# Taking GpSimd's small holding operations out in front of its indirect transfers

**Profiler page.** How to read it: one execution, slowest core, us unless ns; L and a number is a source line. 1 busy time by engine, 2 the same in 40 slices (tenths; PEclk the granted TensorE clock), 3 DMA queues, 4 the chain that set the end, 5 groups by cost and what they waited for, 6 DMA issues and landing times.

```text
span 5347.2 us, 67838 instructions
## 1 busy us (share of the span) xinstructions
PE 3794.3 (71%) x20512; PEld 3209.6 (60%) x20512; DVE 2100.1 (39%) x5406; ACT 1457.7 (27%) x3646; POOL 3824.8 (72%) x4456
## 2 busy tenths in 40 slices
PE   5777777666666666666577764588768868877883
PEld 4566666555555555555455543388658767767773
DVE  7833333444444444443455421133223322312343
ACT  2332111222222222222222200044324424423231
POOL 2226777777777777777777777777777777776677
PEclk8957888666666666666677655599869878987997
DMA  2133333232332333322333323366546646656676
GB/s 79 56 113 108 107 105 98 80 89 84 90 88 86 89 87 87 89 85 77 110 88 92 86 71 90 104 187 188 174 118 196 190 140 186 193 149 185 171 197 172
DMA packets 490706, 639.91 MB, mean 120 GB/s; under 512 B 130760, under 2 KB 400431, under 8 KB 489999
## 3 DMA queue, kind: packets, MB, share of 16 engines
q1 hardware_dynamic: 332684, 365.92, 22.9%
q0 software_dynamic: 157696, 269.98, 18.3%
HBM read 470.37 MB, written 164.69 MB: 119 GB/s over the span
## 4 chain that ended last, share of the span: by engine, by line
POOL 32%; issue 11%; PE 6%; DVE 1%; DMA 1%; ACT 1%; SPq 0%; DVEq 0%; POOLq 0%; ACTq 0%
POOL gathered_rows L708 26%; POOL expert_in_rows L1724 4%; PE bank L1848 3%; PE bank L1833 3%; POOL onehot L1993 2%; DMA gathered_rows<-g_table,idx 1%; PE bank L727 0%; ACT aggT L1884 0%; POOL held L703 0%; DVE aggT L1918 0%; SPq L84 0%; DMA work<-xm_rows 0%; PE bank L1864 0%; DMA expert_out_rows<-aggT 0%; DMA onehot<-expert_out_rows,slots 0%
## 5 line engine op out<-in xcount | busy, mean ns | idle before, releaser
L708 POOL DMA_INDIRECT gathered_rows<-g_table,idx x3328 | 3160.7, 950 | 982.2 <-issue 958.8
L727 PE MATMUL bank<-onehot,gathered_rows 128*128 128x128 f32 x6656 | 1704.5, 365 | 1182.0 <-DMA gathered_rows<-g_table,idx 1169.1
L727 PEld LDWEIGHTS bank<-onehot,gathered_rows 128*128 128x128 f32 x6656 | 1249.1, 241 | 1607.7 <-DMA gathered_rows<-g_table,idx 1048.0
L772 DVE TENSOR_TENSOR aggT<-aggT,bank 128x128 f32 x416 | 119.9, 288 | 1216.9 <-PE bank L727 1198.3
L1833 PE MATMUL bank<-nodes,aggT 128*125 x1920 | 476.0, 392 | 19.6 <-DVE aggT L1918 15.6
L749 DVE TENSOR_TENSOR onehot<-bank,dstT 128x2048 f32<-128x2048 f32 x208 | 474.8, 2283 | 0.4 <-issue 0.4
L1833 PEld LDWEIGHTS bank<-nodes,aggT 128*125 128x125 f32 x1920 | 356.2, 196 | 73.0 <-issue 27.9
L1884 ACT ACTIVATE aggT<-bank,work 128x125 f32<-128x125 f32 x960 | 270.7, 368 | 375.4 <-PE bank L1848 373.7
L1848 PE MATMUL bank<-work,aggT 128*128 128x125 f32 x1920 | 277.3, 306 | 40.7 <-ACT aggT L1884 38.2
L136 ACT ACTIVATE work<-work,eps_ln 125x1 f32<-125x1 f32 x300 | 88.3, 294 | 785.4 <-DVE work L1223 620.5
L1848 PE MATMUL bank<-work,nodes 128*128 128x125 f32 x1920 | 275.6, 305 | 36.9 <-ACT aggT L1884 36.9
(11 more groups left out here) (195 smaller groups left out, 5057.6 us busy)
## 6 DMA issues: line engine op xcount, KB each, us to landing
gathered_rows<-g_table,idx POOLq DMA_INDIRECT x3328, 2.5
aggT<-in_ffn_W SPq DMA_DIRECT2D x97, 512.0 KB, 5.7
nodes<-in_ffn_W SPq DMA_DIRECT2D x88, 512.0 KB
expert_in_rows<-zeros SPq DMA_DIRECT2D x120, 250.0 KB
work<-expert_in_rows SPq DMA_DIRECT2D x120, 224.0 KB
expert_out_rows<-aggT SPq DMA_DIRECT2D x120, 224.0 KB
xnT_tiles<-gathered_rows SPq DMA_DIRECT2D x100, 125.0 KB, 2.1
more<-xnT_tiles SPq DMA_DIRECT2D x100, 125.0 KB
```

Of the source, the lines that this page charges most:

```text
L708: nc.gpsimd.indirect_dma_start(self.rows[:, k, :], None, table, bass.IndirectOffsetOnAxis(ap=idx[par][:, e:e + 1], axis=0)).then_inc(got[k ...
L727: mm = nc.tensor.matmul(window[w][:, 0:G], self.rows[:, k, :], onehot[par][:, e, :], start=(e % WIN == 0), stop=(e % WIN == WIN - 1))
L772: nc.vector.tensor_tensor(at, at, window[w][:, 0:G], ALU.add).then_inc(added, 1)
```

**Timings so far.**

- time, median of 3 runs: 5346.17 us (5340.87 to 5348.09)
- the profiled execution: 5348.96 us, span 5347.2 us
- GpSimd (POOL) busy: 3824.8 us (72%), of which gathers 3160.7 us in 3328 instructions
- TensorE (PE) busy: 3794.3 us (71%)
- VectorE (DVE) busy: 2100.1 us (39%)
- idle time of GpSimd before its gathers: 982.2 us, 958.8 of it put down to "issue"
- share of the chain that ended last: GpSimd 32%, issue 11%, TensorE 6%
- holding operations: 208 in front of gathers, 38.6 us; 50 of combines, 11.4 us; 50 of scatters, 9.5 us

**Task.**

```
edge_index = jnp.stack([src, dst])
xn = _layernorm(x, axis=-1)
x = x + _L0_gnn_ref(xn, W1, b1, W2, b2, edge_index) + _L0_mix_ref(xn[None], ...)[0]
x = x + _L0_ffn_ref(_layernorm(x, axis=-1)[None], Wg, bg, W1, b1, W2, b2)[0]

# each convolution:
msg = h[s] * norm[:, None]                                   # rows gathered by source
out = jax.ops.segment_sum(msg, d, num_segments=num_nodes)    # summed by destination

# the experts:
_, idx = jax.lax.top_k(gate_scores, 2)                       # two experts a node
y = jnp.einsum('teh,ehd->ted', gelu(...), W2) + b2
out = jnp.einsum('ted,te->td', y, mask)
```

**Modification.** The holding operations, their semaphores and the words they write go. The waits for indices, for routes, for the rows to be scattered and for the buffers to be free stay where they were in the program, so that they now stand right in front of an indirect transfer. The loads of the first two tile pairs of `x2` for the combines, which waited for the first and the second holding operation, now both wait for one semaphore that GpSimd counts up when the gathers are summed.

```
-        indexed, held, hot, summed, added, ruled = (...)
+        indexed, hot, summed, added, ruled = (...)
...
                     if live(n, 0, NS):
                         pool.wait_ge(indexed, n + 1)
-                        pool.wait_ge(held, n + 1)
-
-                        nc.gpsimd.tensor_tensor(self.held[:, 0:1], self.held[:, 1:2], self.held[:, 1:2],
-                                                ALU.add).then_inc(held, 1)
                     for e in range(EPT):
...
             def _(dve):
-                dve.sem_inc(held, 1)
...
 class Scatters: def pool(...)
         pool.wait_ge(self.routes.routed, part + 1)
         pool.wait_ge(self.x_in[b], m // 2 * 32 + 32)
-        pool.wait_ge(self.held, m + 1)
-        nc.gpsimd.tensor_tensor(self.word[:, 0:1], self.word[:, 1:2], self.word[:, 1:2], ALU.add).then_inc(self.held, 1)
         for h in range(2):
...
-    def pool_start(self, pool):
-        self.k.nc.gpsimd.memset(self.word, 0.0).then_inc(self.held, 1)
...
 class Combines: def sp(...)
             else:
-                sp.wait_ge(self.held, m + 2)
+                sp.wait_ge(self.started, 1)
...
 class Combines: def pool(...)
         if m == 0:
             pool.wait_ge(summed, k.NS * 2 + 2)
+            pool.sem_inc(self.started, 1)
         if m > 1:
             pool.wait_ge(self.done, m - 1)
         self.experts.wait_part(pool, part)
-        pool.wait_ge(self.held, m + 1)
-        nc.gpsimd.tensor_tensor(self.word[:, 0:1], self.word[:, 1:2], self.word[:, 1:2], ALU.add).then_inc(self.held, 1)
         for h in range(2):
```

More of the change, by code:

```diff
@@ L682, in aggregate @@
         got = [self.sem(f"{name}_row{k}") for k in range(SL)]
-        indexed, held, hot, summed, added, ruled = (self.sem(f"{name}_{k}") for k in (
-            "indexed", "held", "hot", "summed", "added", "ruled"))
+        indexed, hot, summed, added, ruled = (self.sem(f"{name}_{k}") for k in (
+            "indexed", "hot", "summed", "added", "ruled"))
         def steps(body):
@@ L1674, in __init__ @@
         self.x_in, self.sent = ([k.sem(f"scatter_{n}{b}") for b in range(2)] for n in ("x_in", "sent"))
-        self.held = k.sem("scatter_held")
-        self.word = k.extra[0:1, 1796:1798]
         take = k.carve(k.work[:, 1600:2700])
@@ L1936, in __init__ @@
             "x_in", "fetched", "stored"))
-        self.summed, self.done, self.held = (k.sem("combine_" + n) for n in ("summed", "done", "held"))
+        self.summed, self.done, self.started = (k.sem("combine_" + n) for n in ("summed", "done", "started"))
         rows = lambda take: take(2 * k.C)[0:P].rearrange("p (b c) -> p b c", c=k.C)
@@ L1942, in __init__ @@
         self.x2 = [rows(take) for _ in range(2)]
-        self.word = k.extra[0:1, 1792:1794]
         pairs = [(part, first + i) for part, (first, tiles) in enumerate(k.parts) for i in range(0, tiles, 2)]
```

**Predicted.** The prediction took GpSimd's row of transfers to set the pace through both aggregation loops. Steps 12, scatter pairs 3 and combine pairs 1 made 16 us off 5346, less a little: 5331 us, between 5320 and 5352.

**After the run.** The kernel needs nearly the same time, 0.46% less.

The changed kernel takes 5321.86 us (median of 6 runs, 5319.82 to 5324.74), the kernel before 5346.32 us beside it (6 runs, 5340.87 to 5349.43). The ratio is 0.9954 with a 95% interval of 0.9944 to 0.9965, so 24.5 us were gained, or 19 to 30 us by the interval. The change was run once more, later, beside 15 other runs of the kernel before: 5327.09 us against 5348.98 us, ratio 0.9956 (0.9942 to 0.9970). That is 21.9 us by the medians. The forecast of 5331 us with a range from 5320 to 5352 us holds the time, but the gain is larger than the 16 us of its sum.

What follows compares the result with a forecast made beforehand.

Steps and rivals of the forecast that it cites:

- GpSimd's transfers set the pace of the loops: In both aggregation loops GpSimd's transfers run one behind the other and set the pace, starts 1.25 us apart.
- The operation is mostly hidden in the 0.30 us gap between two transfers: At step boundaries on GpSimd, removing the 0.18 us holding operation gives back only about 0.06 us a step.
- 208 steps at 0.06 us are 12 us: Taking the holding operation out before each step's first gather gives about 0.06 us, 12 us over 208 steps.
- The scatter pairs, 3 us: In the second loop, 40 scatter pairs without the holding operation gain about 0.08 us each, 3 us.
- The combine pairs in the tail, 1 us: Only the last 17 or so combine pairs run with GpSimd in front; without the operation they gain 1 us.
- A wait that stands at the transfer costs nothing: The wait for indices, moved to each step's first gather, almost never bites and costs nothing new.
- The way to a slower kernel: A wait before an indirect transfer blocks its early readying: 0.15 us lost a step, about 5380 us; slower by over 0.2%: 0.16.

**Why the gain was forecast right in kind and too small in size.**

The forecast said faster, by about 15 us, with a sum of 16 us. Measured were 24.5 us (interval 19 to 30) and, in a second set of runs, 21.9 us. The main cause is what was forecast: each holding operation lengthened GpSimd's row of indirect transfers a little, and that row sets the pace of both aggregation loops. Taken out in front of the 208 steps alone, the operations gave 16 to 17 us (5332.2 against 5348.4 us), and taken out at the scatter and combine pairs alone 5.5 to 7.5 us (5342.9 against 5348.4 us). Put back in the middle of each step of the changed kernel, they cost 13.4 us (5340.5 against 5327.1 us).

- **GpSimd's transfers set the pace of the loops.** Right. A second operation at each step, which adds 0.26 us to GpSimd's row there, made the whole kernel slower by 208 times that, 54 us. With the operations out, the time from the first to the last gather of each loop fell: loop 1 became 7 to 10.5 us shorter and loop 2 11 us, and the kernel ended 18 to 26 us earlier in the two traces. GpSimd's busy time of 72% of the span did not show this. The starts, 1.25 us apart without a break, did.
- **The operation is mostly hidden in the 0.30 us gap between two transfers, and costs 0.06 us and not its 0.18 us.** Right, and the step that matters most. Its 38.6 us of busy time in front of the gathers gave some 16 us of the kernel's time. The direct test: with a second operation behind the first, the kernel took 5402.8 us, 54 us more, 0.26 us a step. The second carries a wait for the first, some 0.08 of the 0.26 us, but its own 0.18 us count in full. The first is cheap only because it fills a gap, which stays as idle time when it is gone (the idle time in front of the gathers and of the operations at the steps went from 997 to 1026 us).
- **208 steps at 0.06 us are 12 us.** A little low. The traces show 0.046 us from start to start at the boundary, and another 0.018 us in the first gather, which takes 0.96 us behind a holding operation and 0.94 us behind another gather. Together this is 0.064 us, or 13.3 us. The forecast read 0.06 us off the gap alone and did not look at the first gather's duration. The runs with the steps alone changed give 16 us by the medians (interval 11 to 24), the trace of one of them 14.6 us over both loops.
- **The scatter pairs, 3 us.** Mis-sized by a little: 42 pairs and not 40 lie inside the loop, and in front of them the distance from start to start fell by 0.09 us each, 3.8 us. The forecast took 0.08 us from a combine pair.
- **The combine pairs in the tail, 1 us.** Not to be seen. The gap in front of the last combine pair fell from 0.39 to 0.30 us, but the time from the last gather to the end did not follow it. It was 457.7 us with the operations at the pairs and 457.6 us without them, where the granted clock of TensorE over the 60 us behind the last gather was 0.86 both times. In another trace of the same changed kernel it was 452.6 us, at a granted clock of 0.94. There two of three bursts of expert matmuls took 2.0 us instead of 3.6 to 3.8 us. In seven traces of six kernels this time fell from 457.7 to 451.8 us as the clock rose from 0.86 to 0.97, with the operations and without. So the 5 us go with TensorE's clock, which differs from one execution to the next, and a term of 1 us is smaller than that.
- **A wait that stands at the transfer costs nothing.** Right, for a wait that is already fulfilled. The way to a slower kernel was that an indirect transfer behind a wait could not be made ready during the one before it, which would have cost 0.15 us a step. No row shows that: the gathers that carry the wait start 1.25 us after their neighbours. It was not the wait that cost before either. In the changed kernel with the wait left at the gather and the operation in the middle of the step, the distance at the step boundary stayed at 1.248 us and the one in the middle rose to 1.301 us.
- **What is left.** The terms as the traces have them are 13.3 us for the steps and 3.8 for the scatter pairs, 17 us. Two traces with the same clock in the tail, one of the kernel before and one of the changed kernel, differ by 18.1 us, so the terms account for that pair. The other trace of the changed kernel was 26.4 us shorter than that of the kernel before, but 10 us of that are chance: the tail's 5 us, and 5 us from long gathers in loop 1 (40 over 1.0 us; the same kernel had 72 in another execution, and the kernel without holding operations at its steps 71). The medians differ by 22 to 24.5 us. The interval of the second set (16 to 31 us) holds 17 us, that of the first (19 to 30 us) begins just above it. Single runs of one kernel lay up to 11 us apart. Whether the remaining 5 to 7 us in the medians belong to the change stays open.

The 0.94 us of a gather are not the transfer. The Trainium skill, in "Perfetto Trace Analysis", section "DMA Instruction — SWDGE (GPSIMD)", puts the end of such a row at the point where GpSimd's cores have written the last descriptor, and not where the data has moved. The rows agree: a gather landed 2.5 us after its issue in the median before and 2.6 us after the change, while its row lasts 0.94 us. What moved the time of these loops was how closely the instructions follow each other on GpSimd: the landing stayed at 2.5 to 2.6 us in the median while the kernel became shorter.

**What to carry to other kernels.**

Price an instruction in a row of others by the distance of its neighbours' starts with it and without it, and not by its own duration: here 0.18 us of work cost 0.06 us, and a second one of the same kind 0.26 us. Look at the instruction behind it too, which can be longer. When the expected gain is a few tenths of a per cent, look up in several traces of one kernel what moves by itself (long instructions, the granted clock in the tail), and compare stretches at the same clock, before you put a difference between two traces down to the change.

**What was not expected of the hardware.**

- Two neighbouring indirect transfers on GpSimd stand 0.30 us apart, but 0.02 to 0.03 us lie between a transfer and a one-element operation behind it, and 0.15 to 0.18 us between that and the next transfer. So the gap is one between two transfers, and an operation of 0.18 us in it lengthened the row by 0.06 us with all that follows. Operations of another size were not tried.
- A gather behind a one-element operation takes 0.96 us, behind another gather 0.94 us, in all kernels and in both places where the operation was put (0.964 and 0.964 us in the mean of loop 1, against 0.944 us).
- The number of gathers over 1.0 us in loop 1 went from 40 to 72 between two executions of the same kernel, and the time from the last gather to the end from 452.6 to 457.6 us, with a granted clock of 0.94 and 0.86.
